# A top-2 mixture-of-experts layer on routed rows instead of on all tokens

### Which function is being tuned?

```python
N_EXPERTS, TOP_K, D_MOE = 8, 2, 512
att = jnp.einsum('bhqd,bhkd->bhqk', q, k) * (1.0 / math.sqrt(hd))
att = jnp.where(causal[None, None, :, :], att, -jnp.inf)
probs = jax.nn.softmax(att, axis=-1)
fire = jax.nn.sigmoid(st * (probs - thr))
mod = probs * (fire + lk * (1.0 - fire))
mod = mod / (jnp.sum(mod, axis=-1, keepdims=True) + 1e-08)
y = jnp.einsum('bhqk,bhkd->bhqd', mod, v)
x = _layernorm(x + y @ W_proj + b_proj)
t = x @ W_in + b_in
probs = jax.nn.softmax(t @ W_gate + b_gate, axis=-1)
topv, topi = jax.lax.top_k(probs, TOP_K)
route = jnp.zeros_like(probs).at[rows, topi].set(topv / sum(topv))
mid = jax.nn.relu(jnp.einsum('nd,edh->neh', t, W1) + b1)
eout = jnp.einsum('neh,ehd->ned', mid, W2) + b2
x = _layernorm(x + jnp.einsum('ne,ned->nd', route, eout) @ W_out + b_out)
```

### What does the change do?

Six units of batch elements take the place of the whole-batch experts: two of two elements, four of one. For each unit the kernel counts the rows of each expert, gives each (token, expert) pair a slot, rounds each expert up to whole tiles of 128 slots, and writes the rows to a DRAM table by indirect transfers on GpSimd. A unit of n blocks of 128 tokens has 2n + 7 tiles, a number that does not depend on the data: 23, 23, 15, 15, 15, 15, or 106 in all. Each tile loads its expert's weights again from DRAM (516 and 640 floats for each of 128 partitions, 592 KB), by an index read from SBUF. It runs four float32 products of 128 columns up and four down, with ReLU on VectorE alone. The results go back to DRAM and are gathered by indirect transfers on GpSimd, two for each 128 tokens; there are 64 such transfers out and 64 back. VectorE adds the two gathered rows with their weights.

W_out is multiplied into W2 and W_in into W_gate once, in the first batch element. The slot tables (two, 1.5 MB each) are zeroed at the start from the buffer of modt, which the first modulation then waits for. The loop over batch elements is unrolled, and the steps of all units are written out in tables. The ranking and the layernorms compute what they did, the ranking for a whole unit at once.

```diff
+UNITS = [(0, 1), (2, 3), (4,), (5,), (6,), (7,)]
+UNIT_OF = {b: u for u, bs in enumerate(UNITS) for b in bs}
+NU = [NT * len(bs) for bs in UNITS]
+TILES = [2 * n + E - 1 for n in NU]
+XG = 4
+GROUPS = [-(-n // XG) for n in TILES]
+TILE0 = [sum(TILES[:u]) for u in range(len(UNITS))]
+GROUP0 = [sum(GROUPS[:u]) for u in range(len(UNITS))]
+MAXT = max(TILES)
+W1ROW, W2ROW = DM + NC, NC * C + C
+WROW = W1ROW + W2ROW
...
+ROUTE_AT = [STEPS * (bs[-1] + 1) + 26 for bs in UNITS]
...
+IDS_AT = [r + 8 for r in ROUTE_AT]
+SCATTER_EVERY = [3, 3, 3, 3, 2, 1]
+SCATTER_AT = [[r + 9 + d * i for i in range(2 * n)] for r, d, n in zip(ROUTE_AT, SCATTER_EVERY, NU)]
+TILE_EVERY = [5.5, 5, 4, 3.5, 2.5, 2]
...
+TILE_AT = []
+for u in range(len(UNITS)):
+    t0 = SCATTER_AT[u][-1] + 6
+    if u:
+        t0 = max(t0, TILE_AT[u - 1][-1] + 2)
+    TILE_AT.append([t0 + int(TILE_EVERY[u] * j) for j in range(TILES[u])])
+RELU_LAG = [2, 2, 2, 1, 1, 1]
+DOWN_LAG = [5, 5, 5, 4, 4, 4]
+KEEP_LAG = [7, 7, 7, 5, 5, 5]
...
+GATHER_AT = []
+for u in range(len(UNITS)):
+    g0 = max([TILE_AT[u][-1] + KEEP_LAG[u] + 4] + [g[-1] + 1 for g in GATHER_AT])
+    for s in SCATTER_AT[len(UNITS) - 1:]:
+        if s[0] - GATHER_EVERY[u] * 2 * NU[u] < g0 <= s[-1]:
+            g0 = s[-1] + 1
+    GATHER_AT.append([g0 + GATHER_EVERY[u] * i for i in range(2 * NU[u])])
...
+FOLD_AT = [6 + 7 * e for e in range(E)]
...
+            def load_weights(u, j):
+
+                n = TILE0[u] + j
+                if n >= WBUF:
+                    sp.wait_ge(s_keep, n - WBUF + 1)
+                e = sp.value_load(ids[u][0:1, j:j + 1], min_val=0, max_val=E - 1)
+                sp.dma_start(wt[:, n % WBUF, 0:W1ROW], w_pack[bass.ds(e, 1)].rearrange("o p n -> (o p) n"))\
+                    .then_inc(s_wt[n % WBUF], 16)
+                sp.dma_start(wt[:, n % WBUF, W1ROW:WROW], w2_dram[bass.ds(e, 1)].rearrange("o p n -> (o p) n"))\
+                    .then_inc(s_wt[n % WBUF], 16)
+
...
+            sp.dma_start(w2s, w2.rearrange("e (c p) d -> p (e c) d", p=P)).then_inc(s_w2ld, 16)
+            sp.wait_ge(s_const, 1)
+            for n in range(2):
+                sp.dma_start(x_dram[n].rearrange("(j p) d -> p j d", p=P), zeros).then_inc(s_xzero, 16)
...
-                            if p % 2:
-
-                                pool.wait_ge(s_relu, upto(it, lag, PIECES // 2, p // 2 + 1))
-                                if p % (2 * NC) == 1:
-                                    pool.wait_ge(s_rb[p // (2 * NC)], upto(it, lag, 32, 32))
-                                g.tensor_tensor(mid[:, p % MIDRING, :], mid[:, p % MIDRING, :], rb[:, p // NC, :], ALU.mult)\
-                                    .then_inc(s_midg, 1)
...
+                            g.indirect_dma_start(x_dram[u % 2], bass.IndirectOffsetOnAxis(ap=sidx[u][:, k, m:m + 1], axis=0),
+                                                 htok[:, b % 2, m % NT, :], None).then_inc(s_scat[u % 2], 16)
...
+                        if step == GATHER_AT[u][i]:
+                            m, k = divmod(i, 2)
+                            b = UNITS[u][m // NT]
+                            if i == 0:
+                                for ring in range(2):
+                                    pool.wait_ge(s_yst[ring], 16 * SLOT_STORES[u][ring])
+                            if i % (2 * NT) == 0 and b >= 2:
+                                pool.wait_ge(s_comb, b - 1)
+                            g.indirect_dma_start(gat[:, b % 2, k, m % NT, :], None, y_dram[u],
+                                                 bass.IndirectOffsetOnAxis(ap=sidx[u][:, k, m:m + 1], axis=0))\
+                                .then_inc(s_gat[b % 2][m % NT], 16)
...
-                            if p % 2:
-                                act.wait_ge(s_up, upto(it, lag, PIECES, p + 1))
-                                act.wait_ge(s_down, upto(it, lag, PIECES, p - MIDRING + 1))
-                                a.activation(mid[:, p % MIDRING, :], up_bank(it, lag, p), ACT.Relu,
-                                             bias=vcol[:, p:p + 1]).then_inc(s_relu, 1)
...
+                for at, u, g in XTS:
+                    if step == at:
+                        m = GROUP0[u] + g
+                        n = min(XG, TILES[u] - XG * g)
+                        if m >= 2:
+                            act.wait_ge(s_up, XG_UPS[m - 2])
+                        misc_copy("xt", (u, g), xgT[:, m % 2, 0:n, :].rearrange("p n s -> p (n s)"), P * n, -1.0)
...
+                    if n == 0:
+                        dve.wait_ge(s_xzero, 32)
...
-
-                            dve.wait_ge(s_down, upto(it, lag, PIECES, p - MIDRING + 1))
-                            v.scalar_tensor_tensor(mid[:, p % MIDRING, :], up_bank(it, lag, p), nb1[:, p:p + 1],
-                                                   rb[:, p // NC, :], ALU.max, ALU.mult).then_inc(s_mid, 1)
...
+                for u, j in at_tiles(step, KEEP_LAG):
+                    n = TILE0[u] + j
+                    m = GROUP0[u] + j // XG
+                    dve.wait_ge(s_down, n + 1)
+                    if j % XG == 0 and m >= 2:
+                        dve.wait_ge(s_yst[m % 2], 16 * (m // 2))
+                    v.tensor_tensor(yb[:, m % 2, j % XG, :], wt[:, n % WBUF, W1ROW + NC * C:WROW],
+                                    dnbank[:, C * (j % XG):C * (j % XG + 1)], ALU.subtract).then_inc(s_keep, 1)
+                for u, j in at_tiles(step, RELU_LAG):
+                    n = TILE0[u] + j
+                    dve.wait_ge(s_up, n + 1)
+                    if n >= MIDRING:
+                        dve.wait_ge(s_down, n - MIDRING + 1)
+                    v.tensor_tensor(mid[:, n % MIDRING, :, :], upbank[:, :].rearrange("p (c s) -> p c s", s=P),
+                                    wt[:, n % WBUF, DM:DM + NC].unsqueeze(2).to_broadcast([P, NC, P]), ALU.min)\
+                        .then_inc(s_mid, 1)
...
+                    if step == COMB_AT[b]:
+                        u = UNIT_OF[b]
...
+                            dve.wait_ge(s_gat[b % 2][n], 32 * (b // 2 + 1))
+                            ins = v.scalar_tensor_tensor(res[1][:, n, :], gat[:, b % 2, 0, n, :], weight[u][:, 0, m + n:m + n + 1],
+                                                         t1b[:, b % TBRING, n, :], ALU.mult, ALU.add)
+                        settle(ins, 1)
+                        for n in range(NT):
+                            ins = v.scalar_tensor_tensor(res[1][:, n, :], gat[:, b % 2, 1, n, :], weight[u][:, 1, m + n:m + n + 1],
+                                                         res[1][:, n, :], ALU.mult, ALU.add)
+                        settle(ins, 1)
+                        dve.sem_inc(s_comb, 1)
...
-                        last = t.matmul(up_bank(it, lag, p), w1p[i][:, e, P * c:P * (c + 1)], hTp[j][:, :],
-                                        start=(n == 0), stop=(n == 2))
-                    last.then_inc(s_up, 1)
...
-                        last.then_inc(s_bias, 1)
-                    last = t.matmul(dnbank[:, :], w2s[:, p, :], mid[:, p % MIDRING, :], start=False, stop=(p == PIECES - 1))
...
+            def up(u, j):
+                n = TILE0[u] + j
+                m = GROUP0[u] + j // XG
+                if n:
+                    pe.wait_ge(s_mid, n)
+                pe.wait_ge(s_wt[n % WBUF], 32 * (n // WBUF + 1))
+                if j % XG == 0:
+                    pe.wait_ge(misc_emptied, misc_use("xt", (u, j // XG)))
+                for c in range(NC):
+                    last = t.matmul(upbank[:, P * c:P * (c + 1)], wt[:, n % WBUF, P * c:P * (c + 1)],
+                                    xgT[:, m % 2, j % XG, :], start=True, stop=True)
+                last.then_inc(s_up, 1)
+
+            def down(u, j):
+                n = TILE0[u] + j
+                pe.wait_ge(s_mid, n + 1)
+                if n:
+                    pe.wait_ge(s_keep, n)
+                for c in range(NC):
+                    last = t.matmul(dnbank[:, C * (j % XG):C * (j % XG + 1)], mid[:, n % MIDRING, c, :],
+                                    wt[:, n % WBUF, W1ROW + C * c:W1ROW + C * (c + 1)], start=(c == 0), stop=(c == NC - 1))
+                last.then_inc(s_down, 1)
...
+                    if step == FOLD_AT[e]:
+                        if e == 0:
+                            pe.wait_ge(s_w2ld, 16)
+                            pe.wait_ge(s_wiT, 2)
+                        else:
+                            pe.wait_ge(s_fturned, e)
+                        for c in range(NC):
+                            last = t.transpose(dnbank[:, P * c:P * (c + 1)], w2s[:, NC * e + c, :], ident[:, :])
+                        last.then_inc(s_fturn, 1)
+                    if step == FOLD_AT[e] + 2:
+                        pe.wait_ge(s_fturned, e + 1)
+                        if e == 0:
+                            pe.wait_ge(s_wgf, 2)
+                        else:
+                            pe.wait_ge(s_folded, e)
```

(128 more changed lines are left out.)

1133 lines of the change are left out of this document (582 added, 551 removed).

### What did one profiled run look like?

The page is one execution under the profiler, slowest core; times in us unless marked ns, Lnnn a source line. Parts: engine busy times, 40 slices in busy tenths (PEclk is TensorE's granted clock), DMA queues, the critical chain, the costliest instruction groups (busy, mean ns, idle before and its releaser), DMA issues.

```text
span 1011.6 us, 19475 instructions
## 1 busy us (share of the span) xinstructions
PE 870.8 (86%) x5273; PEld 550.5 (54%) x5273; DVE 658.8 (65%) x1750; ACT 717.4 (71%) x1766; POOL 603.4 (60%) x752
## 2 busy tenths in 40 slices
PE   3577877998898988888999988989889998998896
PEld 1345555666555655655555555656555655555553
DVE  2676777676766777767757667667667777763422
ACT  3796887887677778768777787777788787762222
POOL 3674554776567666757567655757476766652242
PEclk9998877999999999999999999999999999999998
DMA  2701103110121003210041003110031003000200
GB/s 76 226 16 37 39 27 100 47 28 27 47 86 42 12 27 99 57 29 26 3 128 27 28 27 98 33 54 20 7 115 42 17 27 98 14 1 1 85 10 11
DMA packets 38884, 47.89 MB, mean 47 GB/s; under 512 B 5820, under 2 KB 25479, under 8 KB 38791
## 3 DMA queue, kind: packets, MB, share of 16 engines
q1 hardware_dynamic: 38790, 46.95, 15.8%
HBM read 38.39 MB, written 8.52 MB: 46 GB/s over the span
## 4 chain that ended last, share of the span: by engine, by line
PE 56%; DVE 16%; issue 13%; ACT 12%; POOL 2%; DVEq 1%; ACTq 0%; SPq 0%; POOLq 0%
PE dnbank L980 15%; PE upbank L967 11%; PE tbank L917 8%; PE misc L930 7%; ACT ering L668 5%; PE sbank L997 5%; DVE modt L719 3%; DVE nmax L858 3%; ACT tring L583 2%; PE sbank L967 2%; PE sbank L999 2%; PE misc L940 2%; PE misc L890 1%; DVE mid L781 1%; ACT t L589 1%
## 5 line engine op out<-in xcount | busy, mean ns | idle before, releaser
L469 POOL TENSOR_TENSOR ering<-ering,rden 128x512 f32<-128x512 f32 (+3 forms) x512 | 358.7, 722 | 316.4 <-DVE rden L709 316.3
L583 ACT ACTIVATE tring<-tbank,hb,hs 128x512 f32<-128x512 f32 (+1 forms) x384 | 263.6, 710 | 86.3 <-PE tbank L917 74.2
L668 ACT ACTIVATE ering<-sbank,nmax 128x512 f32<-128x512 f32 (+3 forms) x512 | 268.6, 528 | 76.2 <-DVE nmax L858 64.4
L858 DVE TENSOR_REDUCE nmax<-sbank 128x1 f32<-128x512 f32 (+3 forms) x512 | 237.7, 485 | 118.6 <-PE sbank L999 117.8
L719 DVE SCALAR_TENSOR_TENSOR modt<-tring,ha,tbank 128x512 f32<-128x512 f32 (+1 forms) x384 | 249.7, 651 | 93.1 <-ACT tring L583 80.9
L980 PE MATMUL dnbank<-mid,w2s 128*128 128x512 f32 x512 | 267.9, 606 | 1.4 <-POOL mid L496 1.1
L917 PE MATMUL tbank<-ident,ering 128*128 128x128 f32 x1280 | 210.7, 283 | 0.2 <-POOL ering L469 0.2
L997 PE MATMUL sbank<-kstack,qstack 128*128 128x512 bf16 (+3 forms) x512 | 145.2, 317 | 76.1 <-ACT ering L668 56.0
L496 POOL TENSOR_TENSOR mid<-mid,rb 128x512 f32<-128x512 f32 x128 | 163.3, 1276 | 56.8 <-ACT mid L607 56.8
L967 PE MATMUL upbank<-hTh,w1h 128*128 128x512 f32 x224 | 170.2, 760 | 21.4 <-DVE hTl L842 8.6
L917 PEld LDWEIGHTS tbank<-ident,ering 128*128 128x128 f32 x1280 | 149.1, 146 | 32.4 <-issue 10.2
(11 more groups left out here) (127 smaller groups left out, 793.0 us busy)
## 6 DMA issues: line engine op xcount, KB each, us to landing
rb<-route_scratch SPq DMA_DIRECT2D x64, 256.0 KB, 3.9
qstack<-q_scratch SPq DMA_DIRECT2D x192, 32.0 KB
q_scratch<-qpart SPq DMA_DIRECT2D x24, 128.0 KB, 2.3
k_scratch<-kpart SPq DMA_DIRECT2D x24, 128.0 KB, 2.3
kstack<-k_scratch SPq DMA_DIRECT2D x32, 96.0 KB
xa<-L_attn_x SPq DMA_DIRECT2D x8, 256.0 KB, 3.0
kstack<-k_scratch SPq DMA_DIRECT2D x32, 64.0 KB
rb<-L_ffn_W SPq DMA_DIRECT2D x1, 2048.0 KB, 14.6
```

Of the source, the lines that this page charges most:

```text
L469: g.tensor_tensor(e, e, rden[:, h % ERING, i:i + 1].to_broadcast([P, w]), ALU.mult).then_inc(s_prob, 1)
L583: a.activation(tring[:, n % TRING, 0:w], tbank[:, c, 0:w], ACT.Tanh, bias=hb[:, h:h + 1], scale=hs[:, h:h + 1]).then_inc(s_tanh, 1)
L668: a.activation(ering[:, h % ERING, P_OFF[q]:P_OFF[q] + w], sbank[:, (CHUNKS * h + Q_BANK[i]) % 2, Q_COL[i]:Q_COL[i] + w], ACT.Exp, bias=nm ...
L858: v.tensor_reduce(nmax[:, h % ERING, i:i + 1], sbank[:, (CHUNKS * h + Q_BANK[i]) % 2, Q_COL[i]:Q_COL[i] + w], AX.X, ALU.max, negate=True). ...
```

### How long did it take before?

| | before |
|---|---|
| median of 3 runs | 1013.42 us (1012.03 to 1015.26) |
| profiled execution | 1013.34 us, span 1011.6 us |
| PE busy | 870.8 us (86%) |
| DVE busy | 658.8 us (65%) |
| ACT busy | 717.4 us (71%) |
| POOL busy | 603.4 us (60%) |
| chain that ended last | PE 56%, DVE 16%, issue 13%, ACT 12%, POOL 2% |
| DMA moved | 47.89 MB, mean 47 GB/s |
| PE waits, largest | sbank L997 for ACT ering L668, 56.0 us in 54 waits |

### What was expected?

The prediction took TensorE to bound the kernel where experts run; 41 us start, 10 us zeroing, eight elements of 90 us, 135 us for 45 tiles and 22 us for the end gave 928 us, 80% between 870 and 990 us.

### Did it help?

Change in run time: +1.4%.

| | before | changed |
|---|---|---|
| median | 1013.23 us (1012.03 to 1015.26, 4 runs) | 1027.74 us (1026.09 to 1029.49, 4 runs) |
| ratio, 95% interval | | 1.0141 (1.0115 to 1.0168) |
| profiled span | 1011.6 us | 1024.7 us |
| last exponential of the attention starts | 898.5 us | 848.9 us |
| from there to the end | 113.1 us | 175.8 us |

The change made the kernel 1.4% slower. The attention ends 49.6 us earlier and what lies behind it takes 62.7 us more; the difference of the two is the 13.1 us between the spans.

What follows compares the result with a forecast made beforehand.

Steps and rivals of the forecast that it cites:

- That TensorE bounds the old kernel beside the experts: Attention with experts beside it, before the change: TensorE busy 108.6 us of 120, against 91.7 on ScalarE, 77.0 on GpSimd.
- That an element without experts takes 80 us, with ScalarE's 78 us as a floor, and 90 us with tiles: Attention, per batch element: 80 us from 20 score products per 25 us, ScalarE floor some 78 us, 90 us expected.
- 10 us for the zeroing: Start of the kernel: 10 us added to 41 us for the zeroing that the first modulation waits for.
- What the tiles add to an element: Attention: about 13 tiles in each batch element, some 32 us of TensorE instead of 50; element expected at 90 us.
- TensorE's price of a tile: Each new tile: two instructions of 0.165 us per product, eight products, about 2.6 us; 106 tiles 280 us, or less.
- The tail: Behind the attention: 45 tiles at 3 us, 135 us in all, plus 22 us for gather, layernorm and store.
- The strongest opposite case: Whole kernel: indexed weight loading at 5 us a tile (225 us tail), indirect transfers holding elements at 100 us; 1098 us.

### Why was the prediction wrong?

The main cause: without any expert work the attention already takes 94 us an element, so taking time from TensorE could shorten it only down to there, and more expert work was left behind it. With the tiles and transfers left out the last exponential of the changed kernel still starts at 778.7 us, 94 us an element, and the kernel takes 846.2 us; an element took 109 us before and 102 us with the tiles. The new tiles keep TensorE busy for 245 us, and its total fell by 152 us, but the attention ended only 49.6 us earlier. The 45 tiles left behind it, at 2.9 to 4.2 us each, and the last gather lengthened the tail by 62.7 us, from 113.1 to 175.8 us. The forecast was 928 us, faster; the kernel took 1027.7 us, slower.

- **That TensorE bounds the old kernel beside the experts**: the traces agree. It was busy 108.6 us of 120 there, and the chain was 56% TensorE's.
- **That an element without experts takes 80 us, with ScalarE's 78 us as a floor, and 90 us with tiles**: this step failed, and it is most of the miss. The 80 us came from 20 score products in 25 us of the first element, which has neither the layernorms nor the ranking of an element before it. The 25 us behind them held only 12, and that element as a whole took 85.9 us. With the tiles left out, the five elements with a routing in them took 93 to 100 us and the three without one 84 to 92 us. With the routing left out as well, the average was still 90 us, the value that the forecast had for an element with tiles. ScalarE's busy time was no floor to come near to: an element of 85 us had no engine busy over 74 us. Why it takes longer than its busiest engine is not shown. A likely reading is that each head passes over four engines in a fixed order and that only two banks hold its scores, but no run changed the order or the number of banks. The eight elements took 820 us instead of 720 us. Leaving the tiles out took 70 us from them, and leaving the routing out of that kernel took a further 29 us.
- **10 us for the zeroing**: it was put ahead of the elements, where it adds nothing, since only the first modulation waits for it. That wait was 5.2 us and lies within the first element (90.9 us against 85.9), which also carries the folding of the weights. So the attention ended 78 us later than summed: 100 us too little for the elements, 22 us too much at the start, the 12 us earlier first exponential among them.
- **What the tiles add to an element**: 10 us were put for 13 tiles, 0.8 us a tile. The sum came out near, 8.8 us an element, by luck: only 61 tiles lie in the attention, 7.6 an element, as the forecast's own 45 tiles behind it imply, and they cost 70 us with all their transfers, 1.15 us each. The parts, each measured by taking it away alone: three quarters of the products 22 us, the indirect transfers 12 us, the width of the ReLU 9 us, the weight loads nothing. These add up to 43 of 70 us; the rest was not isolated.
- **TensorE's price of a tile**: 2.31 us measured, 2.6 us as the upper estimate (13 tiles of it are 34 us; the forecast wrote 32 us).
- **The tail**: 157 us were summed, 175.8 us measured. The term of 3 us a tile held for the last two units (2.91 and 3.03 us) and was too small for the unit before, whose 15 tiles took 4.24 us each; that is the 19 us missing. The last element's final heads, projection and ranking run among the tiles of that unit. With the weights loaded only once, a tile of the last two units fell to 2.3 us, so the 592 KB a tile with their index reads set the pace there, worth 18 us in all.
- **The strongest opposite case**: it had weight loads at 5 us a tile behind the attention, and transfers on GpSimd that hold the attention at 100 us an element, 1098 us in all. The attention did take 102 us an element, but without the transfers it gained 12 us of 820, and a tile behind it took 2.9 to 4.2 us. That the size fitted in the attention was luck.

The 25 us behind the window that gave the 80 us, score products of the old kernel (us, PE busy with their number, weight loads, granted clock, DMA, GB/s):

```profile
75.00:100.00 25.00, 3.80 (x12) 1.23 (x12) 0.90 0.12 33
```

One other reading was open: that the clock made the elements long. The granted clock dropped (0.916 over the span of the changed kernel, 0.837 with the tiles left out, against 0.969 before), and with the tiles left out the elements with more time at 1.2 GHz were the longer ones. With idle products added for TensorE the kernel without tiles had a clock of 0.95 in the attention and took 6.7 us less; the changed kernel took 7 us more. The added products may have cost a part of what the clock gave, so a gain from the clock alone is not measured. But in the changed kernel one element ran at full clock without any added products and still took 105.8 us. So the clock does not account for the long elements.

### What carries over to other kernels?

Before work is taken from the engine that is busiest, find a stretch or make a run in which that work is absent altogether: here the changed kernel without its experts takes 94 us an element against 109, so the attention could gain at most some 120 us, whatever TensorE's busy time said. A stretch read for that must carry all other stages of the steady state, not only the engine's own. And count what the new form leaves behind the overlapped part: here 45 tiles ran behind the attention, in part at the pace of their weight loads, and that cost more than the attention had gained.

### What did the runs show of the hardware?

A long time at half clock is not always time lost. In the attention without tiles TensorE was at 1.2 GHz for about 162 of 580 us (granted clock 0.86); idle products brought that to about 58 us (0.95) and the whole kernel from 846.2 to 839.5 us. The Trainium skill, "TensorE: Matmul & The Clock Gate", Terms, gives the penalty as about the time below full clock times the share of pulses withheld. By that rule the 104 us less at half clock would be worth 52 us in this stretch, an estimate. The kernel gained 6.7 us, net of what the added products cost, which was not measured. TensorE had waits to lose there: it waited 179.3 us for the exponential over the run without tiles.

A gather of 128 rows of 512 bytes held GpSimd for 0.94 to 1.17 us, and gathers issued in a row stood 0.3 us apart. The time to landing of the gathers in the changed kernel:

```profile
DMA to landing us min/median/max: 2.5/3.2/4.7
```

The Trainium skill, "DMA: Bandwidth & Descriptors", Anatomy of one DMA — SWDGE (gpsimd) path, fits 2.0 us plus bytes/436e3, which would be an estimate of 2.15 us for these 64 KB. The trace shows more, 2.5 us at the least and 3.2 us in the median, with weight loads running beside it.
